# A recommendation tower on one core: ScalarE's work among the picks reordered, the third layer in another bank, the last tile's first layer in two halves

**Trace summary.** One profiled execution on the slowest core, in us unless ns is written; L12 is line 12 of the kernel. 1 busy time (PEld: TensorE's weight loads), 2 busy tenths in 40 slices (PEclk: granted clock), 3 DMA queues, 4 the chain that ended last, 5 costly groups with the idle time before them and its releaser, 6 DMA issues.

```text
span 120.3 us, 3890 instructions
## 1 busy us (share of the span) xinstructions
PE 101.9 (85%) x1616; PEld 88.9 (74%) x1616; DVE 72.5 (60%) x208; ACT 66.1 (55%) x196; POOL 70.5 (59%) x77
## 2 busy tenths in 40 slices
PE   4929964904999999999797699979999899967992
PEld 4925843603788888899686699969898799847990
DVE  1199705989769989900468935784557935680111
ACT  7536124059549879393678743683727935572102
POOL 6777777777778777777677776777775000000000
PEclk9999999997699999999999999999999999999999
DMA  2999999999997249766122122212212000000000
GB/s 65 246 255 246 215 210 230 191 233 213 222 224 158 52 84 346 248 160 228 46 69 50 44 71 49 63 52 53 61 44 71 8 0 8 0 5 0 5 0 1
DMA packets 5264, 13.62 MB, mean 113 GB/s; under 512 B 1855, under 2 KB 2495, under 8 KB 4618
## 3 DMA queue, kind: packets, MB, share of 16 engines
q1 hardware_dynamic: 3070, 8.90, 30.5%
q0 software_dynamic: 2176, 4.46, 15.0%
HBM read 13.36 MB, written 0.00 MB: 111 GB/s over the span
## 4 chain that ended last, share of the span: by engine, by line
PE 63%; DMA 16%; ACT 9%; SPq 5%; issue 4%; DVE 3%; ACTq 0%
PE acc_ps L466 19%; PE dots_ps L495 19%; DMA dots<-in_pick_tables 16%; PE dots_ps L579 7%; ACT dots L185 5%; PE turn_ps L560 5%; PE acc_ps L495 3%; PE acc_ps L472 3%; SPq L208 3%; DVE dots L185 3%; PE turn_ps L466 3%; SPq L213 1%; PE dots_ps L472 1%; ACT y_sb L369 1%; PE acc_ps L477 1%
## 5 line engine op out<-in xcount | busy, mean ns | idle before, releaser
L290 POOL DMA_INDIRECT raw<-in_table,rows_sb x64 | 64.6, 1009 | 19.5 <-issue 19.5
L185 DVE COPY dots<-dots_ps 32x48 f32<-32x48 f32 (+1 forms) x128 | 27.1, 212 | 14.8 <-PE dots_ps L579 12.7
L495 PE MATMUL dots_ps<-onehot,tab_hi 125*128 125x512 f32 (+1 forms) x80 | 28.5, 390 | 3.9 <-ACT tab_hi L377 2.1
L322 DVE TENSOR_SCALAR onehot<-pick_ids_sb,pick_rows_sb 125x1024 fp32r<-125x1024 int16 x36 | 26.2, 764 | 5.2 <-DMA pick_ids_sb<-in_pick_ids 2.6
L185 ACT COPY dots<-dots_ps 32x48 f32<-32x48 f32 (+1 forms) x128 | 24.5, 191 | 7.1 <-PE dots_ps L579 5.4
L495 PE MATMUL dots_ps<-onehot,tab_lo 125*128 125x512 f32 (+1 forms) x80 | 27.1, 377 | 0.0
L466 PE MATMUL acc_ps<-dots,tab 128*128 128x128 f32 x196 | 23.6, 278 | 3.4 <-ACT y_sb L369 1.8
L466 PEld LDWEIGHTS acc_ps<-dots,tab 128*128 128x128 f32 x196 | 22.4, 192 | 4.0 <-ACT dots L185 2.4
L495 PEld LDWEIGHTS dots_ps<-onehot,tab_hi 125*128 125x128 f32 x80 | 15.5, 195 | 7.6 <-ACT tab_hi L377 4.1
L495 PEld LDWEIGHTS dots_ps<-onehot,tab_lo 125*128 125x128 f32 x80 | 15.5, 194 | 2.5
L377 ACT CAST tab_hi<-tab 125x1024 fp32r<-125x1024 f32 x8 | 8.1, 1048 | 13.4 <-DMA tab<-in_pick_tables 9.0
(11 more groups left out here) (40 smaller groups left out, 72.2 us busy)
## 6 DMA issues: line engine op xcount, KB each, us to landing
tab<-in_pick_tables SPq DMA_DIRECT2D x3, 896.0 KB
pick_ids_sb<-in_pick_ids SPq DMA_DIRECT2D x5, 256.0 KB, 13.6
raw<-in_table,rows_sb POOLq DMA_INDIRECT x64, 2.5
tab<-in_w SPq DMA_DIRECT2D x1, 1024.0 KB, 5.1
tab<-in_pick_tables SPq DMA_DIRECT2D x2, 448.0 KB
dots<-in_pick_tables SPq DMA_DIRECT2D x1, 896.0 KB
tab<-in_w SPq DMA_DIRECT2D x1, 768.0 KB, 4.5
w_sb<-in_w SPq DMA_DIRECT2D x1, 512.0 KB
```

Source lines behind the costliest of these rows:

```text
L185: last = engine_copy(dst, src)
L290: pool.indirect_dma_start(raw[:, g % RAW_RING, k, :], None, table, bass.IndirectOffsetOnAxis(rows_sb[:, at:at + 1], 0)).then_inc(last_raw_ ...
L322: nc.vector.tensor_scalar(onehot[0:PICK_K, at % ONEHOT_RING, :], pair_ids(n), pick_rows_sb[0:PICK_K, c:c + 1], None, ALU.is_equal).then_in ...
L495: return nc.tensor.matmul(pair_ps(p, s0)[:, i, s0:s1], part[0:PICK_K, p % TABLE_RING, i, EMBED * c:EMBED * (c + 1)], onehot[0:PICK_K, (p * ...
```

**Old kernel.**

- time, median of 3 runs: 122.14 us (121.85 to 124.07)
- the profiled execution: its time, its span: 122.14 us, 120.3 us
- busy: PE, DVE, ACT, POOL: 101.9, 72.5, 66.1, 70.5 us
- chain that ended last: PE 63%, DMA 16%, ACT 9%, SPq 5%, issue 4%, DVE 3%
- 20.00 to 28.70 us: PE busy 4.02 us, clock 1.00, DMA share 1.03
- 28.70 to 33.00 us: PE busy 4.30 us, clock 0.61
- 33.00 to 57.70 us: PE busy 24.70 us, clock 1.00, DMA share 0.64
- 109.00 to 120.30 us: PE busy 8.88 us, clock 1.00

**Reference program.**

```python
# 512 samples, 27 features; ids: 512 x 27; table f: (1000, 1250, 12500 or 125000) x 128, fp32
e = jnp.stack([tbl_f[ids[:, f]] for f in range(27)], axis=1)     # 512 x 27 x 128
dot = jnp.einsum('bnd,bmd->bnm', e, e)                           # all pairs of features
z = dot.reshape(512, 27 * 27)[:, tri_indices]                    # the 351 pairs i < j
h = jnp.concatenate([z, dense_ctx], axis=1)                      # 512 x 367
h = jnp.maximum(h @ W_top1 + b_top1, 0.0)                        # 367 -> 512
h = jnp.maximum(h @ W_top2 + b_top2, 0.0)                        # 512 -> 256
y = h @ W_top3                                                   # 256 -> 1
```

**Modification.** ScalarE's items among the picks are cut into pieces, each with a place of its own in `OUT_ORDER`: the high halves of a pair (a), the one-hot of its last chunk (p), the copy of the picked pair out of PSUM (o), the distances for the last one-hot (q). TensorE's order up to the last tile is as it was. The first warming products go from 14 to 22. The third layer writes bank 1 of `acc_ps` in place of bank 0, and the wait for ScalarE's copy of the tile before (`y_ready`) goes from ahead of layer 1's first half to ahead of its second half. The last tile's layer 1 is cut in two: chunks 2 and 3 (z3) ahead of the third layer of tile 2 (y2), chunks 0 and 1 (w3) behind it.

```diff
-PE_ORDER = """... t10 ... d14 d15 x2 y2 z3""".split()
-OUT_ORDER = """p0 p1 t0 h1 t1 p2 t2 h2 t3 p3 h3 t4 p4 h4 t5 r4 t6 t7 d0 ...
-             ... d14 d15 x2 y2 z3""".split()
+PE_ORDER = """... t10 ... d14 d15 x2 z3 y2 w3""".split()
+OUT_ORDER = """p0 a1 p1 t0 t1 a2 o0 q2 t2 o1 p2 a3 q3 t3 o2 p3 a4 q4 t4 t5 o3 p4 r4 t6 t7 d0 ...
+             ... d14 d15 x2 z3 y2 w3""".split()
...
         def last_h1_ps(m):
-            return (acc_ps, turn_ps)[m // 2][:, m % 2, 0:TILE]
+            return dots_ps[:, 2 + m, 0:TILE] if m < 2 else turn_ps[:, m - 2, 0:TILE]
...
# ScalarE
                         id_distance(1)
-                    if n + 1 < PAIRS:
-                        high_half(2 * n + 2)
-                        high_half(2 * n + 3)
-                    if n >= 1:
+                    else:
                         last_onehot(n)
-                elif kind == "pick_second":
-                    pick_out_of_psum(n - 1)
-                    if n + 1 < PAIRS:
-                        id_distance(n + 1)
+                elif kind == "tables_ahead":
+                    high_half(2 * n)
+                    high_half(2 * n + 1)
+                elif kind == "pick_out":
+                    pick_out_of_psum(n)
+                elif kind == "distance":
+                    id_distance(n)
...
# TensorE
             def layer3(n):
+                if n >= 1:
+                    pe.wait_ge(y_ready, n)
+                if n < TILES - 1:
+                    pe.wait_ge(h2_b, n + 1)
                 for k in range(CHUNKS2):
                     pe.wait_ge((h2_a, h2_b)[k], n + 1)
-                    last = nc.tensor.matmul(acc_ps[0:1, 0, 0:TILE], w3_sb[:, k:k + 1], ...)
+                    last = nc.tensor.matmul(acc_ps[0:1, 1, 0:TILE], w3_sb[:, k:k + 1], ...)
...
             def tile_dots_out(n):
                 pe.wait_ge(dots_out_act, DOTS_OUTS * GROUPS_PER_TILE * (n + 1))
                 pe.wait_ge(dots_out_dve, DOTS_OUTS * GROUPS_PER_TILE * (n + 1))
-                if n >= 1:
-                    pe.wait_ge(y_ready, n)
-                    pe.wait_ge(h2_b, n)
...
-            keep_warm(14)
+            keep_warm(22)
...
                 elif kind == "layer1_second":
+                    if n >= 1:
+                        pe.wait_ge(y_ready, n)
...
+                elif kind == "last_tile_first":
+                    tile_dots_out(n)
+                    for m in (2, 3):
+                        layer1(n, m, last_h1_ps(m)).then_inc((layer1_a, layer1_b)[m % 2], 1)
                 else:
-                    tile_dots_out(n)
-                    for m in range(CHUNKS1):
+                    for m in (0, 1):
                         layer1(n, m, last_h1_ps(m)).then_inc((layer1_a, layer1_b)[m % 2], 1)
-                    for k in range(CHUNKS1):
+                    for i, k in enumerate((2, 3, 0, 1)):
                         ...
```

More of the change, by code:

```diff
@@ L45 @@
 PE_ORDER = """p0 t0 p1 t1 h1 t2 p2 t3 h2 p3 t4 h3 t5 p4 t6 r4 t7 d0 d1 s4 d2 d3 t8 d4 u0 d5 v0 t9 d6 x0 d7 y0
-             t10 d8 u1 t11 d9 v1 t12 d10 x1 d11 y1 t13 d12 u2 t14 d13 v2 t15 d14 d15 x2 y2 z3""".split()
-OUT_ORDER = """p0 p1 t0 h1 t1 p2 t2 h2 t3 p3 h3 t4 p4 h4 t5 r4 t6 t7 d0 d1 s4 d2 d3 t8 d4 u0 d5 v0 t9 d6 x0 d7 y0
-             t10 d8 u1 t11 d9 v1 t12 d10 x1 d11 y1 t13 d12 u2 t14 d13 v2 t15 d14 d15 x2 y2 z3""".split()
+             t10 d8 u1 t11 d9 v1 t12 d10 x1 d11 y1 t13 d12 u2 t14 d13 v2 t15 d14 d15 x2 z3 y2 w3""".split()
+OUT_ORDER = """p0 a1 p1 t0 t1 a2 o0 q2 t2 o1 p2 a3 q3 t3 o2 p3 a4 q4 t4 t5 o3 p4 r4 t6 t7 d0 d1 s4 d2 d3 t8 d4 u0 d5 v0 t9 d6 x0 d7 y0
+             t10 d8 u1 t11 d9 v1 t12 d10 x1 d11 y1 t13 d12 u2 t14 d13 v2 t15 d14 d15 x2 z3 y2 w3""".split()
 TURNS_AMONG_PICKS = 8
@@ L158, in build @@
         DOTS_OUTS = SET // 2
-        kinds = {"p": "pick", "h": "pick_second", "r": "last_pick_near", "s": "last_pick_far", "t": "turn", "d": "dots", "u": "layer1_first", "v": "layer1_second",
-                 "x": "layer2", "y": "layer3", "z": "last_tile"}
+        kinds = {"a": "tables_ahead", "o": "pick_out", "q": "distance", "p": "pick", "h": "pick_second", "r": "last_pick_near", "s": "last_pick_far", "t": "turn", "d": "dots", "u": "layer1_first", "v": "layer1_second",
+                 "x": "layer2", "y": "layer3", "z": "last_tile_first", "w": "last_tile_rest"}
         pe_order, out_order = ([(kinds[x[0]], int(x[1:])) for x in order] for order in (PE_ORDER, OUT_ORDER))
         def last_h1_ps(m):
-            return (acc_ps, turn_ps)[m // 2][:, m % 2, 0:TILE]
+            return dots_ps[:, 2 + m, 0:TILE] if m < 2 else turn_ps[:, m - 2, 0:TILE]
         def turn_out(engine_copy, g, bank):
@@ L352, in _ @@
                     dve_relu(h2[:, 1, :], acc_ps[:, 1, 0:TILE], b2_sb[:, 1:2]).then_inc(h2_b, 1)
-                elif kind == "last_tile":
+                elif kind == "last_tile_first":
                     dve.wait_ge(layer2_b, n)
-                    for i, m in enumerate((1, 3)):
-                        dve.wait_ge(layer1_b, n + 1 + i)
-                        dve_relu(h1[:, m, :], last_h1_ps(m), b1_sb[:, m:m + 1]).then_inc(h1_b, 1)
+                    dve.wait_ge(layer1_b, n + 1)
+                    dve_relu(h1[:, 3, :], last_h1_ps(3), b1_sb[:, 3:4]).then_inc(h1_b, 1)
+                elif kind == "last_tile_rest":
+                    dve.wait_ge(layer1_b, n + 2)
+                    dve_relu(h1[:, 1, :], last_h1_ps(1), b1_sb[:, 1:2]).then_inc(h1_b, 1)
                     dve.wait_ge(layer3_done, n)
@@ L369, in y_out_of_psum @@
                 nc.scalar.copy(y_sb[:, n * TILE:(n + 1) * TILE].rearrange("p (q s) -> p s q", s=SET),
-                               acc_ps[0:1, 0, 0:TILE].rearrange("p (s q) -> p s q", s=SET)).then_inc(y_ready, 1)
+                               acc_ps[0:1, 1, 0:TILE].rearrange("p (s q) -> p s q", s=SET)).then_inc(y_ready, 1)
             def high_half(n):
@@ L450, in _ @@
                     y_out_of_psum(n)
-                elif kind == "last_tile":
+                elif kind == "last_tile_first":
                     act.wait_ge(layer2_b, n)
-                    for i, m in enumerate((0, 2)):
-                        act.wait_ge(layer1_a, n + 1 + i)
-                        act_relu(h1[:, m, :], last_h1_ps(m), b1_sb[:, m:m + 1]).then_inc(h1_a, 1)
+                    act.wait_ge(layer1_a, n + 1)
+                    act_relu(h1[:, 2, :], last_h1_ps(2), b1_sb[:, 2:3]).then_inc(h1_a, 1)
+                elif kind == "last_tile_rest":
+                    act.wait_ge(layer1_a, n + 2)
+                    act_relu(h1[:, 0, :], last_h1_ps(0), b1_sb[:, 0:1]).then_inc(h1_a, 1)
                     act.wait_ge(layer3_done, n)
@@ L468, in layer1, with layer2 @@
                 return last
-            def layer2(k, m, out):
-                return nc.tensor.matmul(out, w2_sb[:, k, 128 * m:128 * (m + 1)], h1[:, k, :], start=k == 0, stop=k == CHUNKS1 - 1)
+            def layer2(i, k, m, out):
+                return nc.tensor.matmul(out, w2_sb[:, k, 128 * m:128 * (m + 1)], h1[:, k, :], start=i == 0, stop=i == CHUNKS1 - 1)
             def layer3(n):
+                if n >= 1:
+                    pe.wait_ge(y_ready, n)
+                if n < TILES - 1:
+                    pe.wait_ge(h2_b, n + 1)
                 for k in range(CHUNKS2):
                     pe.wait_ge((h2_a, h2_b)[k], n + 1)
-                    last = nc.tensor.matmul(acc_ps[0:1, 0, 0:TILE], w3_sb[:, k:k + 1], h2[:, k, :], start=k == 0, stop=k == CHUNKS2 - 1)
+                    last = nc.tensor.matmul(acc_ps[0:1, 1, 0:TILE], w3_sb[:, k:k + 1], h2[:, k, :], start=k == 0, stop=k == CHUNKS2 - 1)
                 last.then_inc(layer3_done, 1)
@@ L602, in _ @@
                                 pe.wait_ge(h1_b, n + 1)
-                            last = layer2(k, m, acc_ps[:, m, 0:TILE])
+                            last = layer2(k, k, m, acc_ps[:, m, 0:TILE])
                         last.then_inc((layer2_a, layer2_b)[m], 1)
@@ L606, in _ @@
                     layer3(n)
-                else:
-                    tile_dots_out(n)
-                    for m in range(CHUNKS1):
+                elif kind == "last_tile_first":
+                    tile_dots_out(n)
+                    for m in (2, 3):
+                        layer1(n, m, last_h1_ps(m)).then_inc((layer1_a, layer1_b)[m % 2], 1)
+                else:
+                    for m in (0, 1):
                         layer1(n, m, last_h1_ps(m)).then_inc((layer1_a, layer1_b)[m % 2], 1)
-                    for k in range(CHUNKS1):
-                        pe.wait_ge((h1_a, h1_b)[k % 2], n + 1 + k // 2)
+                    for i, k in enumerate((2, 3, 0, 1)):
+                        pe.wait_ge((h1_a, h1_b)[k % 2], n + 1 + i // 2)
                         for m in range(CHUNKS2):
-                            last = layer2(k, m, dots_ps[:, m, 0:TILE])
-                            if k == CHUNKS1 - 1:
+                            last = layer2(i, k, m, dots_ps[:, m, 0:TILE])
```

(1 more changed line is left out.)

**After the run.** New time over old: 0.951, so faster.

The changed kernel took 0.951 of the time of the kernel before (95% interval 0.945 to 0.956). That ratio compares the runs within 1.5% of the fastest of each kernel, 4 of the changed kernel's 12 (115.47 to 116.38 us; the other 8 took 118.06 to 119.85) and 9 of 12 of the kernel before; over all 12 runs the medians are 118.65 and 122.34 us, a ratio of 0.970. The profiled execution took 115.47 us, the lowest of its kernel, where the profiled one of the kernel before, 122.14 us, was a middle one; its span is 113.7 us against 120.3.

A forecast was written before the change was run, and what follows sets the result against it. Where the change acts, the prediction took TensorE to be held by ScalarE's order, otherwise to be the bound itself. 122.1 - 6.0 - 0.6 - 0.9 = 114.6 us, plus half a microsecond for small new waits: 115.1 us, range 113.2 to 118.0.

The forecast's parts named there:

- The direction and the range: Whole kernel: 115.1 us, range 113.2 to 118.0; chances faster by over 2% 0.93, within 2% 0.06, slower 0.01.
- 4.5 us of waiting go: Before turn 1: TensorE's 4.5 us wait for ScalarE's copies of turn 0 goes; start about 24.2 us, not 28.7.
- The fall of the clock costs 1.5 us: Behind turn 1's wait, 28.7 to 33.0 us: the stretch at granted clock 0.61 should go, an estimated 1.5 us.
- About 6 us among the picks: Among the picks: wait and slow-clock stretch go, and the earlier start is kept if tables, one-hots and rows keep up.
- its own risk: Among the picks: fetched rows or pair 3's tables too late for a TensorE 6 us ahead; upper end 118.0 us.
- 0.3 us for each of tiles 1 and 2: Layer 1 no longer waits for the third layer's copy (0.6 us each); VectorE's late copies leave 0.3 each, 0.6 together.
- 0.9 us in the last tile: Layer 1 starts at 107.7 us, not 109.2; tile 2's third layer costs some 0.5 us, leaving 0.9 us.
- The warming costs nothing: Kernel start: the 8 further warming products fit into TensorE's idle time before the first table's high half, costing nothing.
- The rival: Turns 1 to 3: rows or pair 3's tables land just in time; about 2 us left, 120.2 us; no separate chance.

**Why the prediction was right, and which terms were off.**

The main cause of the gain is ScalarE's order among the picks. ScalarE stood before tables that had not landed while the copies of turn 0, which TensorE needed, were listed behind them. With the copies ahead, turn 1 starts at 24.2 us in place of 28.7, and the lead grows to 5.4 us at turn 7. With this order alone the kernel took 0.977 of the time before (0.969 to 0.984) and turn 7 started at 52.4 us; with everything else of the change but not this order it took 0.994 (0.989 to 0.999).

**How much of the 0.951 is the order's is known only roughly.** The two parts together give 0.971, not 0.951 (the medians over all 12 runs have a ratio of 0.970); where the other 0.02 comes from no run shows. In the spans of the profiled executions the parts do add up: 4.5 us with the order alone and 2.0 us with all but the order, against 6.6 us for the whole, so that the order would be two thirds. But each span is that of one execution, and the one before was 1.2 us above the lowest of its kernel, which flatters all three.

**The direction and the range** (115.1 us, 113.2 to 118.0) held: 0.951 of the 122.1 us that the prediction started from is 116.1 us. The median over all 12 runs, 118.65 us, lies above the upper end.

**4.5 us of waiting go: right.** Turn 1 came 28.70 - 24.23 = 4.5 us earlier.

**The fall of the clock costs 1.5 us: right in kind, a little large.** With 18 idle products put into the wait, and nothing else changed, turn 1 started no earlier, the granted clock stayed at 1.00 in place of 0.58, and the stretch from turn 1 to turn 2 took 4.38 us in place of 5.73: 1.35 us. The Trainium skill ("TensorE: Matmul & The Clock Gate", Part 1) says that the clock is halved when TensorE idles; the trace agrees, with 0.58 as the mean granted clock from 28 to 32 us, most of it at the lower of the two levels (1.2 GHz), behind 4.5 us without work.

**About 6 us among the picks: this term was a little large.** It measured 5.4 us at turn 7 in the profile of the change (5.8 at layer 1 of tile 0), and 4.4 to 4.7 us in three others with the same order. What the prediction named as its own risk took the rest, in small pieces: 1.5 us of waiting for the fetched rows of turn 2 in the change with 14 warming products, 0.3 us before turn 3 in the order alone, and a second cost that it did not see. In the kernel before, TensorE had 4.5 us to spare before turn 1, and a fall of the clock ahead of it would have been hidden; with the wait gone it counts. In the order alone with 22 warming products the clock was 0.57 from 20 to 24 us and turn 1 started at 25.1 us, 0.9 us later than in the change.

**0.3 us for each of tiles 1 and 2: about half.** From layer 1 of tile 0 to that of tile 1 it took 13.47 us in place of 13.70, and on to tile 2 14.17 in place of 14.25: 0.3 us together, not 0.6. The wait for the third layer's copy went (0.66 us before tile 1, 0.45 before tile 2). But before tile 2 TensorE now waits for VectorE's last copies, as the prediction thought:

```profile
88.94 3.36 PE L470 MATMUL acc_ps<-dots,tab 128*128 128x128 f32 x28 [0.35 <-DVE dots L185]
```

Before tile 1 no wait is left, and there three rows of dot products took 2.8 us in place of 2.5, which nothing explains.

**0.9 us in the last tile: 0.5 us.** The start came 1.34 us sooner counted from tile 2, where the prediction had 1.5 (107.7 in place of 109.2). But from there to the end it took 12.00 us in place of 11.12: the third layer of tile 2 between the halves cost 0.9 us with what surrounds it, not the predicted 0.5. (1.5 less 0.5 is 1.0; the prediction wrote 0.9.) All terms together: 5.83 us ahead at tile 0, + 0.23 + 0.08 + 1.34 - 0.88 = 6.6 us, the difference of the spans.

**The warming costs nothing: not contradicted, and no gain was shown either.** The whole change with 14 warming products took 0.963 (0.952 to 0.974), against 0.951 (0.945 to 0.956) with 22; the intervals overlap. In the trace of the change TensorE still waited 0.9 us behind the warming for the first table's high half, where it had waited 2.1 us before. Of the order alone, 22 warming products in place of 14 made a slower kernel, not a faster one (see what stays open).

**The rival** (rows and tables arrive only just in time, 2 us left) did not happen as a whole: the tables of pair 3 were converted at 32.4 us without a wait ahead, and turn 3 started at 32.9 us in place of 38.5. But it came close. The chain that ended last in the changed kernel now runs through GpSimd's fetches to the rows of turn 2, which landed at 28.52 us, just as TensorE got there:

```profile
19.31 9.21 DMA raw<-in_table,rows_sb
28.57 0.66 PE turn_ps L565 x4
```

So by that trace the next bound behind ScalarE's order is the fetched rows: turn 2 could not have started sooner, whatever ScalarE did.

**Only part of the order is not enough.** With turn 0's copies alone moved ahead, turn 1 started at 23.8 us, but turn 3 waited 2.1 us because the copies of turn 2 stood behind the tables of pair 3, and turn 7 started at 54.7 us in place of 52.4. The time was 0.981 (0.974 to 0.988), which by itself is not told apart from the 0.977 of the whole order.

What stays open: with the order among the picks and 22 warming products, but the old tail, the ratio was only 0.993 (0.989 to 0.998), worse than the order with 14 (0.977), although turn 7 started at 52.6 and 52.4 us. This is the one run that speaks against the order's worth, and it is not explained. Their traces differ behind turn 7 in stops of TensorE that nothing explains, 3.3 us in the one and 1.1 in the other; at turn 7 the one is 0.2 us behind the other, at layer 1 of tile 0 it is 1.2 us. That these stops make the difference is argued from one trace of each, and was not tried by itself; the two ratios also come from different chips.

**What to carry to other kernels.**

Where an in-order engine serves both transfers and a faster engine, look at what is listed behind each of its waits for a DMA: work that is ready, and that another engine stands for, goes ahead of it, at every such wait and not only at the longest. When a wait goes, the slow stretches that it used to hide begin to count, so the gain can be less than the wait and its clock loss together. And compare kernels at landmarks in the trace (here turn 1, turn 7, each tile) beside the total: total times that spread by 3% hide which part moved. And check whether the parts of a change, measured alone, add up to the whole: here they gave 0.971, and the whole 0.951.

**What the runs showed of the hardware.**

TensorE stopped without a visible cause in long rows of short matmuls, for 0.2 to 1.55 us at a time, 0 to 3.3 us in a run. The places go with the count of instructions before them: 16 more matmuls at the start moved the stops from behind products 97 and 79 of two rows of 128 to behind 81 and 64, and two kernels with the same count stopped at the same three places. Whether a stop comes and how long it is differs: at one and the same place it took 1.10, 1.36 and 1.53 us in three kernels, and at another 0.81 and 1.55 us in two of them and nothing in the third. Between the two stops of the order alone lie 31 + 16 + 79 = 126 products, each with its weight load, so 252 instructions; between the three stops with 22 warming products they are 254 and 252. The Trainium skill ("Runtime: NRT & Kernel Launch", Instruction fetch mechanics) says that instructions are fetched in blocks of 16 KiB, 256 instructions, and that crossing a block is mostly hidden. The distance agrees with that block, and so does the profile's row of the instruction queue of the kernel after, 13 packets for 0.21 MB:

```profile
q8 instruction: 13, 0.21, 0.8%
```

That the fetch is the cause of the stops is not shown by a run; if it is, "mostly hidden" does not hold where they add up to 3.3 us.

About the same idle time lowered the clock in one trace and not in another. In the changed kernel TensorE stood 2.4 us behind turn 0 and the clock stayed at 1.00; in the order alone with 22 warming products it stood 0.9 and 1.2 us around turn 0, and the clock was 0.57 from 20 to 24 us.

Fetched rows came late while tables loaded, with the DMA share at 1.0. Turn 0 of the kernel before still waited for its rows at 17.8 us, although the last of its fetches had been issued on GpSimd at 8.7 us, and the last row fetch for turn 2 of the changed kernel took 9.2 us to land. The times from issue to landing that the profile of the changed kernel gives run from 2.5 to 9.3 us, with a median of 2.9.
